# Both attentions of a decoder layer: products in whole fp32 on slices of 32 of TensorE's rows or columns

**Profile.** One profiled execution on the slowest core, in us unless ns is written; L12 is line 12 of the kernel. 1 busy time (PEld: TensorE's weight loads), 2 busy tenths in 40 slices (PEclk: granted clock), 3 DMA queues, 4 the chain that ended last, 5 costly groups with the idle time before them and its releaser, 6 DMA issues.

```text
span 720.0 us, 11494 instructions
## 1 busy us (share of the span) xinstructions
PE 621.1 (86%) x3515; PEld 531.5 (74%) x3515; DVE 523.0 (73%) x1070; ACT 446.7 (62%) x1230; POOL 181.6 (25%) x183
## 2 busy tenths in 40 slices
PE   4769899968898786999999999998688889999990
PEld 4668888857896676888888888887576867777760
DVE  4856867778665566677787777777654879898855
ACT  3438878858565345666666666666552168888830
POOL 0220200145102843004040404010503043454420
PEclk9959999977899898999999999999779899999996
DMA  8856544375439285446464645554566612322337
GB/s 271 253 158 177 156 107 113 102 180 116 88 83 213 74 201 142 103 124 174 109 171 122 176 127 155 137 155 112 183 280 220 248 59 74 102 87 98 106 118 265
DMA packets 45590, 106.98 MB, mean 149 GB/s; under 512 B 13818, under 2 KB 16890, under 8 KB 44386
## 3 DMA queue, kind: packets, MB, share of 16 engines
q1 hardware_dynamic: 39342, 84.90, 42.3%
q0 software_dynamic: 5632, 20.62, 9.2%
q10 hardware_dynamic: 564, 0.82, 0.4%
HBM read 72.56 MB, written 33.75 MB: 148 GB/s over the span
## 4 chain that ended last, share of the span: by engine, by line
PE 52%; DVE 17%; ACT 9%; issue 9%; DMA 6%; POOL 2%; ACTq 2%; DVEq 1%; SPq 0%; POOLq 0%
PE bank L1497 21%; PE scores L1497 15%; PE bank L1614 7%; PE bank L1583 5%; DVE probs L1193 4%; ACT probs L916 4%; DVE rowmax L1174 3%; ACT oT L927 2%; DVE probsT_lo L1184 2%; DMA pk<-qk_scratch_lo 2%; ACTq L583 1%; PE scores L1570 1%; DVE x_res L1475 1%; POOL results_by_choice L832 1%; ACT probsT_hi L906 1%
## 5 line engine op out<-in xcount | busy, mean ns | idle before, releaser
L916 ACT ACTIVATE probs<-scores,negmax 100x100 f32<-100x100 f32 (+1 forms) x256 | 112.4, 455 | 19.7 <-DVE negmax L1177 16.9
L1184 DVE TENSOR_TENSOR probsT_lo<-bank,probsT_hi 128x400 fp32r<-128x400 f32 (+1 forms) x128 | 70.6, 570 | 29.6 <-ACT probsT_hi L906 28.8
L1193 DVE TENSOR_SCALAR probs<-probs,rowrec 100x100 f32<-100x100 f32 (+1 forms) x256 | 88.6, 409 | 2.3
L1583 PE MATMUL bank<-ident,probs 100*128 100x100 f32 (+2 forms) x512 | 65.8, 262 | 22.2 <-DVE probs L1193 16.0
L1583 PEld LDWEIGHTS bank<-ident,probs 100*128 100x128 f32 (+2 forms) x512 | 55.6, 152 | 32.7 <-DVE probs L1193 22.0
L906 ACT ACTIVATE probsT_hi<-bank 128x400 fp32r<-128x400 f32 (+1 forms) x128 | 61.1, 501 | 27.7 <-PE bank L1583 27.0
L1497 PE MATMUL bank<-cx,xwk 128*128 128x362 f32 x360 | 71.0, 349 | 2.6 <-issue 2.6
L1174 DVE TENSOR_REDUCE rowmax<-scores 100x4 f32<-100x400 f32 (+1 forms) x64 | 71.0, 1110 | 2.0 <-PE scores L1560 2.0
L1497 PE MATMUL bank<-xwv,cx 128*128 128x512 f32 (+1 forms) x264 | 66.6, 401 | 1.5 <-POOL cx L790 1.5
L1497 PEld LDWEIGHTS bank<-cx,xwk 128*128 128x128 f32 x360 | 63.2, 202 | 5.2 <-issue 4.9
L927 ACT ACTIVATE oT<-bank,xbv 32x100 f32<-32x100 f32 x128 | 42.9, 335 | 34.6 <-PE bank L1614 33.3
(11 more groups left out here) (297 smaller groups left out, 1649.1 us busy)
## 6 DMA issues: line engine op xcount, KB each, us to landing
kp<-k_scratch_hi SPq DMA_DIRECT2D x32, 362.0 KB, 5.2
raw<-in_w SPq DMA_DIRECT2D x8, 1024.0 KB, 9.2
stage<-in_ctx POOLq DMA_DIRECT2D x16, 362.0 KB, 4.0
k_scratch_hi<-knat SPq DMA_DIRECT2D x16, 362.0 KB, 2.5
k_scratch_lo<-knat SPq DMA_DIRECT2D x16, 362.0 KB, 3.2
kp<-k_scratch_lo SPq DMA_DIRECT2D x16, 362.0 KB, 6.6
raw<-in_w SPq DMA_DIRECT2D x8, 512.0 KB, 8.8
sums<-results_by_choice SPq DMA_DIRECT2D x8, 512.0 KB, 7.4
```

The costliest lines, as they stand in the source:

```text
L916: last = nc.scalar.activation(P[:, j, probs_col(n):probs_col(n) + src.shape[-1]], src, ACT.Exp, bias=nb[:, j:j + 1], scale=SCALE, accum_ou ...
L1184: nc.vector.tensor_tensor(PT[1][0:kc, c, :], bank[4 + ci % 2][0:kc, 0:4 * T], PT[0][0:kc, c, :], ALU.subtract).then_inc(pt_lo, 1)
L1193: last = nc.vector.tensor_scalar(P[:, j, c0:c0 + width], P[:, j, c0:c0 + width], rr[:, j:j + 1], None, ALU.mult)
L1583: last = nc.tensor.transpose(bank[4 + ci % 2][0:kc, T * j:T * (j + 1)], P[:, j, probs_col(n) + 128 * c:probs_col(n) + 128 * c + kc], ident ...
```

**Timings so far.**

| what | before |
| --- | --- |
| median of three executions | 716.74 us |
| the profiled execution, its own time | 722.26 us |
| the profiled execution, span | 720.0 us |
| TensorE matmul busy | 621.1 us (86%), 3515 matmuls |
| VectorE busy | 523.0 us (73%) |
| ScalarE busy | 446.7 us (62%) |
| low halves of the probabilities, VectorE, line 1184 | 70.6 us, 128 operations |
| evictions of the heads, ScalarE, line 927 | 42.9 us in each attention, 128 operations each |
| HBM read, written | 72.56 MB, 33.75 MB |

**Reference program.**

```python
q = transpose(qkv[:, :, 0]); k = transpose(qkv[:, :, 1]); v = transpose(qkv[:, :, 2])   # B,H,100,32
scores = einsum('bhqd,bhkd->bhqk', q, k) / sqrt(32) + causal
out = einsum('bhqk,bhkd->bhqd', softmax(scores), v)
x = x + out @ w_out.T + b_out
...
Q = ln(x) @ Wq.T + bq; K = ctx @ Wk.T + bk; V = ctx @ Wv.T + bv     # K, V: 361 tokens
scores = einsum('bhsd,bhtd->bhst', Q, K) / sqrt(32)
ctx_ = einsum('bhst,bhtd->bhsd', softmax(scores), V)
x = x + ctx_ @ Wo.T + bo
...
x = x + experts(ln(x)) + shared(ln(x))
```

**Change tried.** The values are kept in one fp32 tile instead of two halves, and so are the probabilities (two tiles now take turns by step). The value product is four matmuls a chunk, one a head, each of 32 value columns by 100 probability columns, that write 32 partitions each of the same bank at columns 0 to 99; one eviction takes all four heads. In the second attention ScalarE writes queries and keys with their bias as whole fp32 in the layout of the projection; the scores of a head are one matmul on the 32 rows where the head lies, 361 columns. The trips of queries and keys of the second attention through memory are gone. The scores of the first attention, all projections and everything behind the attentions stay as they were, in halves. Evictions of value projections move to VectorE alone; those of the second attention's queries and keys are ScalarE's alone. Semaphores are counted anew for this.

```diff
--- before.py
+++ after.py
-        v = [sb(f"v_{h}", [128, 2, 3, D], F32R) for h in ("hi", "lo")]
+        v = sb("v", [128, 2, 3, D])
+        cursor[0] += size([128, 2, 3, D])
...
-        PT = [sb(f"probsT_{h}", [128, 3, 4 * T], F32R) for h in ("hi", "lo")]
+        PT = [sb(f"probsT_{i}", [128, 3, 4 * T]) for i in range(2)]
...
-        knat = [at(f"knat_{i}", [128, 2, 2, SP], F32R, a_wqk + 16384 + 5792 * i) for i in range(2)]
...
-        kp = at("kp", [96, 4, 4, SP], F32R, packs_at + 2 * 11584)
-        qp = at("qp", [96, 2, 4, 4, T], F32R, packs_at + 2 * 11584 + 23168)
...
+        kf = [at(f"keys_{i}", [128, 4, SP], F32, where) for i, where in enumerate((self_end + 2048, packs_at + 2 * 11584))]
+        qf = at("queries", [128, 4, B * T], F32, nat_at)
...
-        hi_units = [u for u in units if u[0] not in ("O", "XO")]
+        hi_units = [u for u in units if u[0] not in ("O", "XO", "V", "XV")]
+        hi_units = [u for u in hi_units if u[0] not in ("Q", "K")]
         hi_at = {u: i for i, u in enumerate(hi_units)}
+
+        kept_units = [u for u in units if u[0] in ("Q", "K")]
+        kept_at = {u: i for i, u in enumerate(kept_units)}
+        out_at = {u: i for i, u in enumerate([u for u in units if u not in kept_at])}
...
-        def k_place(b):
-
-            return knat if b > 0 else knat0
+        def unit_done(eng, u):
+
+            if u in kept_at:
+                eng.wait_ge(heads_kept, kept_at[u] + 1)
+            else:
+                eng.wait_ge(unit_out, out_at[u] + 1)
...
             if kind == "Q":
-                return bk[:, 0:2 * T], [y[:, 4 * (a % 2) + b, :] for y in nat], xbq[:, b:b + 1]
+                return bk[:, 0:2 * T], [qf[:, b, 2 * T * a:2 * T * (a + 1)]], xbq[:, b:b + 1]
             if kind == "K":
-                return bk[:, 0:SP], [y[:, b // 2, b % 2, :] for y in k_place(a)], xbk[:, b:b + 1]
+                return bk[:, 0:SP], [kf[a % 2][:, b, :]], xbk[:, b:b + 1]
             if kind == "V":
-                return bk[0:T, :], [y[0:T, a % 2, b, :] for y in v], None
+                return bk[0:T, :], [v[0:T, a % 2, b, :]], None
             if kind == "XV":
-                return bk[0:KEYS[b], :], [y[0:KEYS[b], a % 2, b, :] for y in v], None
+                return bk[0:KEYS[b], :], [v[0:KEYS[b], a % 2, b, :]], None
...
-            def store_k(b, w):
-
-                sp.wait_ge(unit_out, unit_at[("K", b, 2 * w + 1)] + 1)
-                for h in range(2):
-                    sp.dma_start(ks_d[h][b, w], k_place(b)[h][:, w, :, :].bitcast(F32)).then_inc(k_stored[w], 16)
-
-            def load_k(b, w):
-                sp.wait_ge(k_stored[w], 16 * 2 * (b + 1))
-                if b > 0:
-                    sp.wait_ge(scores_ok, NSELF + 4 * (b - 1) + 2 * w + 2)
-                for r, h in enumerate((0, 0, 1)):
-                    sp.dma_start(kp[32 * r:32 * r + 32, :, 2 * w:2 * w + 2, :].rearrange("p j m t -> p j (m t)").bitcast(F32),
-                                 ks_d[h][b, w].rearrange("(j d) m t -> d j (m t)", d=32)).then_inc(kpacked[w], 16)
...
-            for b in range(B):
-                if b > 0:
-                    for w in range(2):
-                        store_k(b, w)
-                        load_k(b, w)
-                if b >= 4:
-                    store_row(b - 4)
-                if b + 1 < B:
-                    if b > 0:
-                        sp.wait_ge(scores_ok, NSELF + 4 * b)
-                    load_q(b + 1)
+            for b in range(4):
+                store_row(b)
...
+                if u in kept_at:
+                    nc.scalar.activation(dst[0], src, ACT.Identity, bias=bias).then_inc(heads_kept, 1)
...
-                    if n > 0:
-                        act.wait_ge(pv_ok, n)
-                    nc.scalar.activation(PT[0][0:kc, c, :], bank[4 + ci % 2][0:kc, 0:4 * T], ACT.Copy).then_inc(pt_hi, 1)
+                    if n > 1:
+                        act.wait_ge(pv_ok, n - 1)
+                    nc.scalar.activation(PT[n % 2][0:kc, c, :], bank[4 + ci % 2][0:kc, 0:4 * T], ACT.Copy).then_inc(pt_hi, 1)
...
-                for j in range(4):
-                    last = nc.scalar.activation(oT[32 * j:32 * j + 32, g, :], heads_bank(n)[32 * j:32 * j + 32, T * j:T * (j + 1)],
-                                                ACT.Identity, bias=bias[32 * j:32 * j + 32, g:g + 1])
-                last.then_inc(o_out, 1)
+                nc.scalar.activation(oT[:, g, :], heads_bank(n)[:, 0:T], ACT.Identity, bias=bias[:, g:g + 1]).then_inc(o_out, 1)
...
+                if kind in ("V", "XV"):
+                    dve.wait_ge(unit_mm, i + 1)
+                    if kind == "V" and a >= 2:
+                        dve.wait_ge(pv_ok, 8 * (a - 1))
+                    if kind == "XV":
+                        dve.wait_ge(pv_ok, NSELF + 4 * (a - 1) if a > 0 else 24)
+                    nc.vector.tensor_copy(dst[0], src).then_inc(unit_out, 1)
+                    return
...
-            def tail_low(n, chunks):
-                for c in chunks:
-                    ci = chunk(n, c)
-                    kc = T if n < NSELF else KEYS[c]
-                    dve.wait_ge(pt_hi, ci + 1)
-                    nc.vector.tensor_tensor(PT[1][0:kc, c, :], bank[4 + ci % 2][0:kc, 0:4 * T], PT[0][0:kc, c, :],
-                                            ALU.subtract).then_inc(pt_lo, 1)
...
-                    pe.wait_ge(q_loaded[b % 2], 16 * 3 * (b // 2 + 1))
-                    pe.wait_ge(kpacked[g // 2], 16 * 3 * (b + 1))
+                    unit_done(pe, ("Q", b // 2, g))
+                    unit_done(pe, ("K", b, g))
                     pe.wait_ge(exp_ok, n)
                     if n == NSELF:
-                        pe.wait_ge(unit_out, first_cross)
+                        units_done(pe, first_cross)
                     for j in range(4):
-                        last = nc.tensor.matmul(bank[j][0:T, 0:SP], qp[:, b % 2, j, g, :], kp[:, j, g, :], start=True, stop=True)
+                        head = slice(32 * j, 32 * j + 32)
+                        last = nc.tensor.matmul(bank[j][0:T, 0:S], qf[head, g, T * b:T * (b + 1)], kf[b % 2][head, g, 0:S],
+                                                start=True, stop=True)
...
-                steps = [(c, s, m) for c in range(nchunks(n)) for s, m in PASSES]
-                for i, (c, s, m) in enumerate(steps):
+                for c in range(nchunks(n)):
                     kc = T if n < NSELF else KEYS[c]
-                    if i % 3 == 0:
-                        pe.wait_ge(pt_lo, chunk(n, c) + 1)
-                    last = nc.tensor.matmul(heads_bank(n)[:, 0:4 * T], v[s][0:kc, buf, c0 + c, 128 * g:128 * (g + 1)],
-                                            PT[m][0:kc, c, :], start=i == 0, stop=i == len(steps) - 1)
+                    pe.wait_ge(pt_hi, chunk(n, c) + 1)
+                    for j in range(4):
+                        h = slice(128 * g + 32 * j, 128 * g + 32 * (j + 1))
+                        last = nc.tensor.matmul(heads_bank(n)[32 * j:32 * j + 32, 0:T], v[0:kc, buf, c0 + c, h],
+                                                PT[n % 2][0:kc, c, T * j:T * (j + 1)], start=c == 0,
+                                                stop=c == nchunks(n) - 1)
                 last.then_inc(pv_ok, 1)
```

More of the change, by code:

```diff
@@ L129, in decoder_layer @@
         xwo = [at(f"xwo_{i}", [128, KD, D], F32R, a_wout + 8192 * i) for i in range(2)]
-        knat = [at(f"knat_{i}", [128, 2, 2, SP], F32R, a_wqk + 16384 + 5792 * i) for i in range(2)]
         cx = [[at(f"cx_{i}{h}", [128, KD, SP], F32R, packs_at + 11584 * i + 5792 * h) for h in range(2)] for i in range(2)]
-        knat0 = [at(f"knat0_{h}", [128, 2, 2, SP], F32R, packs_at + 11584 + 5792 * h) for h in range(2)]
-        kp = at("kp", [96, 4, 4, SP], F32R, packs_at + 2 * 11584)
-        qp = at("qp", [96, 2, 4, 4, T], F32R, packs_at + 2 * 11584 + 23168)
-        assert 2 * 11584 + 23168 + 12800 + packs_at <= nc.sbuf_usable_end
+        kf = [at(f"keys_{i}", [128, 4, SP], F32, where) for i, where in enumerate((self_end + 2048, packs_at + 2 * 11584))]
+        qf = at("queries", [128, 4, B * T], F32, nat_at)
+        assert self_end + 2048 + 5792 <= nc.sbuf_usable_end
         def region(start, end):
@@ L230, in decoder_layer @@
         J3 = [2, 3, 7]
-        qs_d = [nc.dram_tensor(f"q_scratch_{h}", [128, B, 4, T], F32, kind="Internal").ap() for h in ("hi", "lo")]
         qk_d = [nc.dram_tensor(f"qk_scratch_{h}", [B // 2, 2, 128, 4, 2 * T], F32, kind="Internal").ap() for h in ("hi", "lo")]
-        ks_d = [nc.dram_tensor(f"k_scratch_{h}", [B, 2, 128, 2, SP], F32, kind="Internal").ap() for h in ("hi", "lo")]
         NROWS = B * 128
@@ L279, in decoder_layer @@
         packed = [sem(f"packed{i}") for i in range(2)]
[L280 to L283, removed]
+        heads_kept = sem("heads_kept")
         late_hi = sem("late_hi")
@@ L438, in ctx_pieces @@
             elif b == 1:
-                w = ("stored", 16 * 2)
```

(82 more changed lines are left out.)

20 lines of the change are left out of this document (removed).

**Estimate beforehand.** The prediction took TensorE to set the pace where the change acts. From 716.7 us it took 35, 12, 5 and 8 us of savings and gave back 12, for 669 us; it predicted 670 us, range 645 to 708.

**Effect.** Change in run time: -4.3%.

The changed kernel takes 687.32 us (median of four executions, 686.53 to 689.87); the kernel before took 718.27 us beside it. The ratio is 0.957, with a 95% interval of 0.953 to 0.962: faster by 4.3%, some 31 us.

The account below looks back on a forecast made before the run.

Parts of the forecast that it names:

- The forecast of 0.55 us a step: Second attention's values: 0.55 us instead of 1.65 if the four column groups overlap, 32 x 1.1 = 35 us saved.
- the sum: Whole kernel: 716.7 - 35 - 12 + 12 - 5 - 8 = 669 us.
- The strongest rival: Both attentions: whole fp32 tiles don't run side by side, scores cost 62 us, values 16; near 782 us, slower 0.15.
- The rival's 16 us: Values in both attentions, if tiles don't run side by side: 32 x 0.5 = 16 us more.
- its own rule: In the rival, each head pays four passes in turn, as whole fp32 tiles don't run side by side.
- No change: Second attention's scores: at most 0.7 us a group if four row groups run side by side, against 0.66 today.
- The 12 us set aside: Taken back from the gain for imperfect overlap and for the array changing its shape twice a round.
- The term that failed: Near 490 us the key-store, row-store order goes, as do key and query loads before the second attention: 8 us saved.
- 12 us for the values: First attention's value products, one chunk: 32 x 0.37 = 12 us saved.
- 5 for shorter dependent steps: First attention: dropped low halves and three of four head evictions shorten dependent steps where TensorE idles: 5 us saved.

**Why the prediction was right in its direction and 17 us too low.**

**The main cause, as forecast.** The value product of four heads was nine matmuls of 128 value columns by 400 probability columns, of which three quarters of the output was thrown away; it is now twelve small whole fp32 matmuls that run side by side on 32 columns each. In a step of the second attention this takes TensorE 0.65 us instead of 1.65. With this part alone changed the kernel took 683.9 us for 716.7 (ratio 0.950, 0.942 to 0.958), so it carries the whole gain of 29 to 31 us. It is the side by side that pays, not the type: with the same product as whole fp32 matmuls of the full width, evicted head by head as before, it took 2.11 us a step and the kernel 711.5 us (one execution), 24 us over the changed kernel. The forecast of 0.55 us a step, 35 us of TensorE's time, was close: 32 x 1.0 = 32 us. What failed is that the rest of the sum took such a saving for the same saving of the whole; the terms follow.

**The strongest rival.** That whole fp32 tiles would not overlap, near 782 us, did not occur. 2.11 us for the full width against 0.66 in four column groups is a factor of 3.2. The Trainium skill (TensorE: Matmul & The Clock Gate, "Measured speedup vs the span model") has 3.07 times for four row groups and 2.38 for three column groups; the factor here, for four column groups and whole fp32, lies a little above both. Full-width whole fp32 is 0.70 us a chunk, four times the 0.18 us of one product of halves, and that agrees with the four passes that the Trainium skill states (FP8 and Floating Point Precision, "TensorE Precision Notes"). That price for the values was right, then: one head after another they would take 2.2 us a step, and the full width took 2.11. The rival's 16 us for the values of both attentions cover the second alone; its own rule (0.73 us for 0.55 in each step of the first) gives 6 more. For the scores no run takes the four heads in turn; by the price of the columns that would be 4 x 0.63 = 2.5 us (an estimate from the 0.70 us for 400 columns), and they took 0.80.

**The scores.** "No change" was nearly so: four score matmuls take 0.80 us for 0.67, but with the scores' part alone ordinary steps stayed at 8.52 to 8.59 us (8.54 before), as the transposes behind them took less. The values' 0.1 us a step short of the forecast makes 3 us. The 12 us set aside for imperfect overlap and for the array's change of shape were far more than that; they covered other losses by luck.

**The term that failed: queries and keys no longer pass through memory, 8 us.** It gained nothing. With scores, keys and queries alone changed the kernel took 721.0 us, slower by 0.6% (0.3 to 0.9%). The key store and the row store that stood one behind the other in the chain near 490 us had been read as a price; without the key store the last two steps between scores took 18.7 us together, with it 19.5. At the way into the stage the first step grew from 23.3 to 28.3 us with this part alone, and the third fell from 11.4 to 7.4. Beside the value products it did the same: the first step took 16.6 us without it (GpSimd busy for 10.0 of them) and 25.0 with it (23.2), the third 11.1 and 7.3. The trace of the whole change shows there GpSimd's splits on top of VectorE's layer norms (4.05 us for 1.00) and normalisation (5.25 us for 1.36).

**The term that was missing: a new loop sets the step.** The sum took TensorE's saving as the step's: 32 us in the second attention. From its first to its last scores only 21.2 were won. TensorE alone would now need 7.44 us for a step; the step was 7.76 (8.54 before), since the exponentials wait behind ScalarE's copy of the third transposed chunk, which waits behind TensorE's key projection, and the next transposes wait behind both and the normalisation. With the probabilities in two tiles by turns and the exponentials ahead of that copy, ordinary steps fell to 7.45 us and the kernel to 671.7 us. That this is near the 669 of the forecast sum is chance, as other terms of the sum had failed.

**What that loop exposed.** Every fourth step, GpSimd's split of the next context lengthens the four normalisations from 1.36 to 3.2 us. Now that VectorE is in the loop, TensorE stood still for 2.1 us in such a step. In two of the four such steps between 300 and 440 us its granted clock then was 0.85 instead of 1.00, and the step took 11.5 us instead of 10.0: 1.5 us more went in slower matmuls behind the idle time. Holding only these splits back by waits, with no work taken away, cut the four to 8.1 us each at a clock of 1.00, 10.7 us in sum, and the kernel took 678.4 us. Transfers are not the cause: a normalisation took 1.36 us with the DMA share at 1.06 beside it. The Trainium skill (SBUF — State Buffer, "SBUF: two separate sides") says that VectorE in a two-port mode and GpSimd hold a shared pair of ports by an exclusive lock. The traces agree: operations from on-chip memory were stretched, the row maximum, which reads the accumulators, stayed at 1.65 us beside GpSimd's work.

**The first attention: the second term that failed.** 12 us for the values and 5 for shorter dependent steps were forecast; the second attention's first scores came 7.3 us earlier. Windows views of its steps (us, busy time of PE, PEld, DVE, ACT and POOL, granted clock, DMA share, GB/s), before and then after: 21 steps, the nine behind them, and one of the nine by itself:

```profile
42.48:145.60 103.12, 98.06 (x680) 86.62 (x678) 72.18 (x220) 79.77 (x302) 7.42 (x7) 0.96 0.50 136
145.60:211.17 65.57, 54.66 (x338) 49.67 (x336) 49.21 (x127) 42.99 (x150) 18.65 (x14) 0.82 0.47 112
164.89:169.01 4.12, 4.12 (x37) 4.11 (x36) 3.13 (x9) 4.08 (x16) 1.24 (x1) 1.00 0.33 112
```

```profile
42.18:137.90 95.72, 93.97 (x779) 78.97 (x778) 61.06 (x200) 56.30 (x238) 7.43 (x7) 0.96 0.51 140
137.90:204.01 66.11, 57.44 (x382) 49.81 (x381) 40.92 (x105) 32.88 (x120) 18.64 (x14) 0.74 0.28 77
157.34:164.88 7.54, 7.54 (x43) 7.02 (x41) 3.31 (x7) 3.95 (x14) 2.92 (x2) 0.50 0.11 31
```

In the 21 steps 7.4 us were won, 0.35 a step, as forecast (0.37 a step for the values); with the values in full-width whole fp32 it was 2.9 us. In the nine behind them nothing was: TensorE idles there in both kernels (10.9 and 8.7 us), its granted clock fell from 0.82 to 0.74, and one step of 4.12 us took 7.54 with the clock at 0.50, the level of 1.2 GHz. The kernel with the exponentials ahead in the second attention, whose first attention is the same as the changed kernel's, had that step at 4.22 us with the clock at 0.96. So the rest of the 12 us and the 5 us for the dependent steps were not seen. Why the clock fell further, no run isolates.

**The 17 us.** Against the sum, 3 us are missing from the values' own saving in the second attention, 11 were lost between its first and last scores (the way in, the loop and the long steps), 10 are missing in the first attention and 8 were not there to win; the 12 set aside and 6.8 us won behind the last scores, which the sum did not name, stand against them. That leaves 13 us, and 4 more as the profiled execution of the kernel before was that much longer than its other times. These are differences of single profiled executions, and the parts overlap, so they show only the order of size.

**What stays open.** Whether the scores' part also costs the whole change the 3.4 us between 683.9 and 687.3: the ratios' intervals overlap (0.942 to 0.958 and 0.953 to 0.962). In one profiled execution each, the second attention took 3.4 us more from its first to its last scores with that part than without (274.3 for 270.8). And the 6.8 us won behind the last scores: they come with the value product (187.6 us are left there with it alone changed, 195.0 with the scores' part alone, 194.4 before), but were not traced to a wait.

**What to carry to other kernels.**

If a matmul computes blocks of which only the diagonal is used, small products on separate column groups pay even when the type costs four passes: price them by the columns that stream, then by how many groups run together. When the bounding engine gets a shorter step, add up the longest loop through the other engines, in the order in which each takes its work; here 0.3 us a step were lost there, and another order with a second tile for the probabilities gave them back. Look where GpSimd's work lies against VectorE's operations on that loop: two waits were worth 9 us. And read the granted clock of a stretch before and after: where the bounding engine comes to idle, part of its saving can go in slower matmuls.

**What the runs showed of the hardware that was not expected.**

- Whole fp32 matmuls on four column groups or four row groups overlap well: twelve of 100 columns in 0.65 us; four of 361 columns in 0.80 us. Full width, 400 columns, costs 0.70 us.
- GpSimd beside VectorE: two layer norms 4.05 us for 1.00, four normalisations up to 5.25 us for 1.36, and even a scaling of 100 x 4 numbers 1.80 us for 0.17.
- After a step in which TensorE was busy 6.16 of 12 us, its granted clock was 0.67 in the next 10 us (between the levels of 1.2 and 2.4 GHz on average), and a key projection took 3.56 us for 2.01. Part of what is won in one step can so be lost in the next ones.
- Transfers beside VectorE did not lengthen it: four normalisations took 1.36 us with a DMA share of 1.06.
